# Norms in the query bank, six x buffers and VectorE sums in an attention and feed-forward layer on eight cores

## The chip, the cores and the metric
The kernel runs on all eight cores of one Trainium2 chip, each with its own part of the work and no exchange between them. The time is that of the slowest core, in microseconds (us), as the device measures it. The kernel before takes 1582.65 us, the median of 3 runs (1582.0 to 1583.83).

## The reference, cut to what matters
```python
def _L0_attn_ref(x, w_aq, w_ak, w_av, w_ao):      # B,T,M = 4,2048,2048; G,H,D = 4,4,128
    q = einsum('bim,ghmd->bghid', x, w_aq); k = einsum('bim,gmd->bgid', x, w_ak)
    v = einsum('bim,gmd->bgid', x, w_av)
    q, k = _rope(q), _rope(k)
    s = einsum('bghij', q * D**-0.25, k * D**-0.25) - 1e30 * (i < j)
    p = softmax(s)
    return einsum('bghij,bgjd->bghid' then 'bghid,ghdm->bim', p, v, w_ao)
x = x + _L0_attn_ref(_layernorm(x), w_aq, w_ak, w_av, w_ao)
h = _layernorm(x)                                  # feed-forward, HID = 5632, integer weights
x = x + down(silu(gate(h)) * up(h))
```
Sixteen query heads share four groups of keys and values. Two cores take one batch element: each computes keys and values for all 2048 rows, and queries, attention and feed-forward for 1024 rows of its own.

## The kernel before
Each engine has its own written list of instructions; semaphores alone order them against each other. An engine runs its list strictly in order, so the place of a wait in a list decides what is held up behind it.

Stage A normalises the 16 tiles of x (128 rows each), transposes them and makes keys and values. `stage_a` writes the order out once and every engine fills it with its own part: T(t) is tile t's transposition (16 matmuls against the identity, TensorE L310), K(c,g) the keys of four tiles for group g (16 matmuls of 128x512, L330), V(t) the values of a tile (L345), Q(n) the first queries, N(0) their norms. The order is T(0) to T(3), then for c and g: K(c,g), T(4(c+1)+g), V(4(c-1)+g). On VectorE, `norm_x` takes the row statistics (4 `bn_stats`, L667), and `rope_k` rotates the keys (L693 to L703) and takes the maximum of their squared norms (`max_k`, L708). In `rope_k(c,g)` the statistics of tile 4c+g+6 come first, before the rotation. The squared norms are a matmul of ones with squares (`norms_k`, L318, into bank 6), which waits for the maximum before it. On ScalarE, `apply_x(t)` makes three small steps and writes the normalised tile (L570, three buffers); `evict_xt(t)` copies the transposed tile (L577) and then applies tile t+2.

The x tiles come through four buffers. The loads stand on SyncE's queue: tile t waits until tile t-4 has been applied. The weights stand on GpSimd's queue: the value weights `wv` wait for the second filling of x buffer 1, which is tile 5:
```python
        q.wait_ge(x_in[1], 32)
        for i in range(4):
            q.dma_start(wv[i].ap(), dwv[i]).then_inc(wv_in[i], 16)
```
The head stage walks 192 units U = 12h + u. Half 0 of the queries has units u = 0 to 3, half 1 has u = 4 to 11 with key tiles in the order 0, 7, 1, 6, 2, 5, 3, 4. Each unit holds two key tiles (j = 0, 1). TensorE makes `scores(U)` (L399), then `weighted(U - 2)`: values times exponentials (PV, L421) and the sum of the exponentials over the keys as a matmul with ones into bank 6 (L428). ScalarE takes the exponential of each unit (L627), VectorE multiplies the diagonal part by a mask (L783), in all but units 4, 6, 8 and 10, which lie wholly under the diagonal and are 512 wide. Between the units stand blocks of the next head's query matmuls (L362, bank 7, `QBLOCKS`, u = 0 to 7). ScalarE copies the queries of a half (L601) at u = 4 (half a) and u = 8 (half b), GpSimd squares them (L273), VectorE rotates them in parts (`part_q` 0 to 3: L693, L695, L698, L703): half a at u = 4 to 6, half b at u = 8 (part 0), 9 (parts 1 and 2) and 10 (part 3). At u = 10 TensorE makes both norms of the next head (L378) into a pair of score banks, VectorE takes one maximum over both (L753) at u = 11, and a chain of small steps over VectorE and ScalarE gives the bias that the next head's first exponential needs. Since the norms use score banks, `score_banks` shifts the parity of units, and scores(0) waits for the maximum, scores(1) and scores(11) for the exponential of the unit just before.

Behind the heads come the output projection (L463), the second normalisation and the feed-forward part (L495, L526).

Of the kernel before, what the change touches and what calls it, by code (L numbers as in the profile page):

```python
# [14 lines left out]
NT = 16  # L15
# [22 lines left out]
def stage_a(T, K, V, Q, N):  # L38


    for t in range(4):
        T(t)
    for c in range(4):
        for g in range(G):
            K(c, g)
            if c < 3:
                T(4 * (c + 1) + g)
            if c:
                V(4 * (c - 1) + g)
    V(12)  # L50
    Q(0)
    V(13)
    Q(1)
    V(14)
    N(0)
    V(15)

# [16 lines left out]
def score_banks(U):  # L74


    h, u = U // NH, U % NH
    return 2 * ((13 * h + u + (u == 11 and h + 1 < HEADS)) % 2)


def norm_banks(h):

    return 2 * ((13 * (h - 1) + 11) % 2) if h else 2


def build():
# [45 lines left out]
    xst = [at(f"a_xst{i}", (32, 40, 144, 152)[i], [128, M], F32) for i in range(4)]  # L132
# [10 lines left out]
    t2 = at("a_t2", 178, [128, 512], F32)  # L143
    lnz = [at(f"a_lnz{i}", 184 + 2 * i, [128, 512], F32) for i in range(2)]
# [25 lines left out]
    def bankb(b):  # L170
# [4 lines left out]
    x_in = sems(nc, "x_in0", "x_in1", "x_in2", "x_in3")  # L175
# [10 lines left out]
    s_mm, exp_done, mask_done, pvz_mm, lnz_done, rz_done, o_done = sems(  # L186
        nc, "s_mm", "exp_done", "mask_done", "pvz_mm", "lnz_done", "rz_done",
# [15 lines left out]
    def sync(y):  # L203
        def x_load(t):
            if t >= 4:
                y.wait_ge(xln_done, t - 3)
            y.dma_start(xst[t % 4].ap(), dx[t * 128:(t + 1) * 128, :]).then_inc(x_in[t % 4], 16)
# [48 lines left out]
    def gpsimd(q):  # L256
# [12 lines left out]
        for h in range(HEADS):  # L269
            for n in (2 * h, 2 * h + 1):  # L270
                q.wait_ge(qcp_done, n + 1)
                q.wait_ge(n2q_mm, h)
                q.tensor_tensor(sqq[n % 2].ap(), qraw[n % 2].ap(), qraw[n % 2].ap(),  # L273
                                ALU.mult).then_inc(sqq_done, 1)
            q.wait_ge(q_mm, 2 * h + 2)
            if h + 3 < HEADS:
                q.dma_start(wq[h % 3].ap(), dwq[h + 3]).then_inc(wq_in[h % 3], 16)
            if h == 0:
                q.wait_ge(v_mm, NT)
                q.wait_ge(k_mm, 4 * G)  # L280
            if h < 12:
                q.dma_start(wo[h].ap(), dwo[h]).then_inc(wo_in0, 16)
# [19 lines left out]
    def tensor(e):  # L302
# [65 lines left out]
        def norms_q(h):  # L368

            e.wait_ge(sqq_done, 2 * h + 2)  # L370
            if h:
                e.wait_ge(exp_done, NH * (h - 1) + 10)
            else:
                e.wait_ge(kr_step, 64)
                e.wait_ge(sqk_done, 16)
            b = norm_banks(h)
            for half in range(2):
                mm = e.matmul(bank(b + half), ones.ap(), sqq[half].ap(), start=True, stop=True)  # L378
            mm.then_inc(n2q_mm, 1)

        def scores(U):
# [15 lines left out]
            b = score_banks(U)  # L397
            for j in range(2):
                mm = e.matmul(bank(b + j)[:, c0:512],  # L399
# [6 lines left out]
        def weighted(U):  # L406
# [20 lines left out]
            for j in range(2):  # L427
                mm = e.matmul(bank(6)[:, c0:512], ones.ap(),  # L428
                              PT[U % 4].ap()[:, j * 512 + c0:(j + 1) * 512],
                              start=(first and j == 0), stop=(last and j == 1))  # L430
# [5 lines left out]
        for U in range(NU + 2):  # L436
# [5 lines left out]
            if h + 1 < HEADS:  # L442
# [3 lines left out]
                if u == 10:  # L446
                    norms_q(h + 1)
# [20 lines left out]
        def transpose_x2(k):  # L468
            e.wait_ge(x2n_done, k + 1)
            if k == 0:  # L470
                e.wait_ge(lnz_done, NQ)
                e.wait_ge(qcp_done, NQ)
# [76 lines left out]
    def scalar(s):  # L549
# [15 lines left out]
        def apply_x(t):  # L565
# [4 lines left out]
            s.activation(xln[t % 3].ap(), xst[t % 4].ap(), AF.Identity, bias=r[:, 2:3],  # L570
                         scale=r[:, 1:2]).then_inc(xln_done, 1)

        def evict_xt(t):
# [6 lines left out]
            if t + 2 < NT:  # L580
                apply_x(t + 2)

# [33 lines left out]
        for U in range(NU + 2):  # L616
# [3 lines left out]
            if U < NU:  # L620
# [3 lines left out]
                if U >= 4:  # L624
# [3 lines left out]
                             bank(score_banks(U), 2).rearrange("p (j q) -> p j q", j=2)[:, :, c0:512],  # L628
# [34 lines left out]
    def vector(v):  # L663
# [16 lines left out]
        def norm_x(t):  # L680
            v.wait_ge(x_in[t % 4], 16 * (t // 4 + 1))
            if t >= 3:
                v.wait_ge(xln_done, t - 2)
            for i in range(4):
                stats(xst[t % 4].ap(), t, i, bn_step)
# [29 lines left out]
        def rope_k(c, g):  # L715
            if c < 3 and 4 * c + g + 6 < NT:
                norm_x(4 * c + g + 6)
# [9 lines left out]
            if i:  # L727
                max_k(i - 1)

# [20 lines left out]
        def max_q(h):  # L750
            v.wait_ge(n2q_mm, h + 1)
            qm = qmx.ap()[:, (h % 2) * 8:(h % 2) * 8 + 8]
            v.tensor_reduce(qm[:, 0:2], bank(norm_banks(h), 2).rearrange("p (j q) -> p j q", j=2),  # L753
                            AX.X, ALU.max).then_inc(qmax_done, 1)
            if h == 0:
                v.wait_ge(k2_step, 2)
            v.wait_ge(qmax_done, h + 1)
# [19 lines left out]
        def mask_diagonal(U):  # L777
            h, u, half, kp, c0 = unit(U)
            both = PT[U % 4].ap().rearrange("p (j q) -> p j q", j=2)
            if half == 0 or kp >= 4:  # L780
# [3 lines left out]
                                ALU.mult).then_inc(mask_done, 1)  # L784

# [6 lines left out]
        for U in range(NU + 2):  # L792
            h, u = U // NH, U % NH
            if h + 1 < HEADS and u == 11:
                max_q(h + 1)
            if U < NU:
                mask_diagonal(U)
# [173 lines left out]
```

## Time and profile before
| | |
|---|---|
| median of 3 runs | 1582.65 us |
| the profiled execution: time, span of its slowest core (core 3) | 1574.39 us, 1572.3 us |
| spans of the eight cores | 1568.3 to 1572.3 us |
| mean granted TensorE clock | 0.993 to 0.995 of full speed |
| busy: TensorE, VectorE, ScalarE, GpSimd | 94%, 33%, 26%, 9% |
| stage A, heads, the rest (core 3) | to 198.5, to about 533, to 1572.3 us |

The profile is of one execution, on its slowest core. A row of the timeline gives the start, the duration, the engine, the line of the code and, in brackets, the idle time before it with what ended it. Consecutive matmuls overlap: one of 128x512 is shown with 379 ns, while a chain of them advances by some 216 ns each.

### The profile page before, as it was taken

What the parts mean: (1) busy time and instruction counts of PE and PEld (TensorE: products, weight loads), DVE (VectorE), ACT (ScalarE), POOL (GpSimd) and SP (SyncE); (2) the same over time, 40 slices, a digit from 0 to 9 for tenths busy, and PEclk for the clock granted to TensorE, in tenths of its full rate; (3) what the DMA queues carried; (4) which work ended last, traced back from release to release, by engine and by line L of the source; (5) the groups of instructions that cost most, each with busy time, mean ns of one, the idle gap of its engine ahead of it and who ended that gap; (6) DMA issues with size and microseconds to landing.
All of it is one profiled execution on the core that took longest, in us unless ns stands there. A gap on an engine that the chain in (4) does not pass through costs nothing.

```text
span 1572.3 us, 19500 instructions; the slowest of 8 cores (1568.3 to 1572.3 us)
## 1 busy us (share of the span) xinstructions
PE 1484.2 (94%) x7344; PEld 693.4 (44%) x7344; DVE 514.3 (33%) x835; ACT 416.5 (26%) x542; POOL 141.2 (9%) x208
## 2 busy tenths in 40 slices
PE   1599999999999899999999999999999999999998
PEld 1245444444444444444444444444444444444443
DVE  3585445555555344311111111111111112221312
ACT  5565166666676433300000000000000000000000
POOL 0000021212211100000000000000001000100000
PEclk9889999999999999999999999999999999999999
DMA  9932023323210964264454444444445235757672
GB/s 245 240 109 41 4 51 55 54 55 54 40 29 1 172 203 153 98 138 70 79 81 71 77 80 74 74 81 77 71 81 88 46 54 101 154 116 147 129 131 67
DMA packets 40121, 145.08 MB, mean 92 GB/s; under 512 B 4960, under 2 KB 5088, under 8 KB 35808
## 3 DMA queue, kind: packets, MB, share of 16 engines
q0 software_dynamic: 24768, 90.19, 34.6%
q1 hardware_dynamic: 15264, 53.66, 10.8%
q8 instruction: 61, 1.00, 0.3%
q14 instruction: 28, 0.23, 0.1%
HBM read 217.23 MB, written 16.78 MB: 149 GB/s over the span
## 4 chain that ended last, share of the span: by engine, by line
PE 84%; DVE 5%; ACT 5%; DMA 4%; issue 2%; ACTq 0%; DVEq 0%; SPq 0%
PE ps L495 39%; PE ps L526 19%; PE ps L362 6%; PE ps L463 6%; DMA a_xst<-x_kv 4%; PE ps L345 4%; ACT a_PT L627 3%; PE ps L330 3%; PE ps L399 2%; PE ps L421 2%; PE ps L428 2%; DVE s_qmx L753 1%; DMA c_xo<-x_kv 1%; DVE a_t L698 1%; DVE a_t L695 1%
## 5 line engine op out<-in xcount | busy, mean ns | idle before, releaser
L495 PE MATMUL ps<-c_x2T,d_wt 128*128 128x512 bf16 x2816 | 608.1, 379 | 1.7 <-ACT c_x2T L651 1.7
L495 PEld LDWEIGHTS ps<-c_x2T,d_wt 128*128 128x128 bf16 x2816 | 275.5, 98 | 333.9 <-issue 1.9
L526 PE MATMUL ps<-e_wd,d_gu 128*128 128x512 bf16 x1408 | 304.1, 379 | 1.6 <-DVE d_gu L851 1.6
L851 DVE SCALAR_TENSOR_TENSOR d_gu<-ps,s_sut,d_gsil 128x1024 bf16<-128x1024 f32 x44 | 56.5, 1284 | 502.7 <-PE ps L495 502.7
L526 PEld LDWEIGHTS ps<-e_wd,d_gu 128*128 128x128 bf16 x1408 | 137.7, 98 | 168.0 <-issue 2.1
L660 ACT ACTIVATE d_gsil<-ps,s_sgt 128x1024 f32<-128x1024 f32 x44 | 49.1, 1117 | 545.1 <-PE ps L495 545.1
L627 ACT ACTIVATE a_PT<-ps,s_nbq 128x1024 bf16<-128x1024 f32 x192 | 172.3, 903 | 63.1 <-PE ps L399 53.3
L362 PE MATMUL ps<-a_xlT,a_wq 128*128 128x512 bf16 x512 | 130.3, 379 | 0.0
L399 PE MATMUL ps<-a_qT,a_KT 128*128 128x512 bf16 (+3 forms) x384 | 93.5, 325 | 27.4 <-DVE s_qmx L753 20.8
L463 PE MATMUL ps<-a_wo,a_oT 128*128 128x512 bf16 x512 | 111.8, 379 | 0.0
L291 POOL DMA_DIRECT2D d_wt<-w_gu x88 | 47.0, 537 | 646.9 <-PE ps L495 619.7
L844 DVE TENSOR_SCALAR e_wd<-e_wd 128x2048 bf16<-128x2048 bf16 x44 | 30.3, 695 | 199.9 <-DMA e_wd<-w_d 199.9
L421 PE MATMUL ps<-a_PT,a_VT 128*128 128x512 bf16 (+3 forms) x384 | 93.6, 325 | 0.3 <-DVE a_PT L783 0.3
L428 PE MATMUL ps<-a_PT,s_ones 128*128 128x512 bf16 (+3 forms) x384 | 93.7, 326 | 0.1
L273 POOL TENSOR_TENSOR a_sqq<-a_qraw 128x512 bf16<-128x512 f32 x32 | 48.7, 1522 | 308.6 <-ACT a_qraw L601 308.6
L463 PEld LDWEIGHTS ps<-a_wo,a_oT 128*128 128x128 bf16 x512 | 49.8, 98 | 58.8
L330 PE MATMUL ps<-a_xlT,a_wk 128*128 128x512 bf16 x256 | 64.0, 407 | 11.7 <-ACT a_xlT L577 10.1
L362 PEld LDWEIGHTS ps<-a_xlT,a_wq 128*128 128x128 bf16 x512 | 47.8, 98 | 49.5 <-issue 3.1
L399 PEld LDWEIGHTS ps<-a_qT,a_KT 128*128 128x128 bf16 x384 | 33.2, 97 | 80.1 <-issue 48.2
L783 DVE TENSOR_TENSOR a_PT<-a_PT,s_mask 128x256 bf16<-128x256 bf16 x128 | 37.3, 292 | 91.3 <-ACT a_PT L627 90.5
L345 PE MATMUL ps<-a_wv,a_xlT 128*128 128x512 bf16 x256 | 57.7, 379 | 0.0
L821 DVE TENSOR_SCALAR d_wt<-d_wt 128x2048 bf16<-128x2048 bf16 x88 | 56.7, 686 | 0.0
(63 smaller groups left out, 789.4 us busy)
## 6 DMA issues: line engine op xcount, KB each, us to landing
d_wt<-w_gu POOLq DMA_DIRECT2D x88, 512.0 KB, 5.2
e_wd<-w_d POOLq DMA_DIRECT2D x44, 512.0 KB, 5.6
a_xst<-x_kv SPq DMA_DIRECT2D x16, 1024.0 KB, 17.8
a_wq<-w_q POOLq DMA_DIRECT2D x16, 512.0 KB, 6.2
a_wo<-w_o POOLq DMA_DIRECT2D x16, 512.0 KB, 8.7
c_xo<-x_kv SPq DMA_DIRECT2D x8, 1024.0 KB, 7.8
r_buf<-c_rt SPq DMA_DIRECT2D x8, 1024.0 KB, 4.7
e_rsl<-r_buf SPq DMA_DIRECT2D x32, 256.0 KB, 8.0
```

Source lines behind the costliest of these rows:

```text
L330: mm = e.matmul(bank(2 + i % 2), wk[g].ap()[:, mc * 128:(mc + 1) * 128], xlT[c].ap()[:, mc * 512:(mc + 1) * 512], start=(mc == 0), stop=(m ...
L345: mm = e.matmul(bank(4 + t % 2), xlT[c].ap()[:, mc * 512 + j * 128:mc * 512 + (j + 1) * 128], wv[mc // 4].ap()[:, (mc % 4) * 512:(mc % 4 + ...
L362: mm = e.matmul(bank(7), wq[h % 3].ap()[:, mc * 128:(mc + 1) * 128], xlT[c].ap()[:, mc * 512:(mc + 1) * 512], start=(mc == 0), stop=(mc == ...
L399: mm = e.matmul(bank(b + j)[:, c0:512], KT.ap()[:, g * T + j * 1024 + kp * 128: g * T + j * 1024 + (kp + 1) * 128], qT[h % 2].ap()[:, half ...
L421: e.matmul(bank(4 + half)[:, c0:512], VT.ap()[:, (8 * j + kp) * 512 + g * 128:(8 * j + kp) * 512 + (g + 1) * 128], PT[U % 4].ap()[:, j * 5 ...
L428: mm = e.matmul(bank(6)[:, c0:512], ones.ap(), PT[U % 4].ap()[:, j * 512 + c0:(j + 1) * 512], start=(first and j == 0), stop=(last and j = ...
L463: mm = e.matmul(bank(n % 6), oT.ap()[:, h * 1024 + k * 128:h * 1024 + (k + 1) * 128], wo[h].ap()[:, p * 512:(p + 1) * 512], start=(h == 0) ...
L495: mm = e.matmul(bank(b0 + p), wt[(2 * hc + w) % 8].ap()[:, mc * 128:(mc + 1) * 128], x2T.ap()[:, mc * 1024 + p * 512:mc * 1024 + (p + 1) * ...
L526: return e.matmul(bank(t), guT[hc].ap()[:, t * 128:(t + 1) * 128], wd[i % 5].ap()[:, hh * 512:(hh + 1) * 512], start=(hc == 0), stop=(hc = ...
L627: s.activation(PT[U % 4].ap().rearrange("p (j q) -> p j q", j=2)[:, :, c0:512], bank(score_banks(U), 2).rearrange("p (j q) -> p j q", j=2) ...
L821: v.tensor_scalar(wt[i % 8].ap(), wt[i % 8].ap(), -128.0, None, ALU.add).then_inc(deq_done, 1)
L851: v.scalar_tensor_tensor(guT[hc].ap(), bank(6 if hc % 2 else 2, 2), sut.ap()[:, hc:hc + 1], gsil[hc % 2].ap(), ALU.mult, ALU.mult).then_in ...
```

## The change
Four things are changed.

1. The norms of the next head's queries go to bank 7, where the queries were, one half at a time: half a at u = 9, half b at u = 10. VectorE takes a maximum for each, at the head of its list for u = 10 and u = 11. The second norm waits for the first maximum, the next query block for the second one. The scores alternate plainly between the two pairs of banks, and no scores wait for a maximum any more.
2. Six x buffers: tiles 0 to 5 have one each, tiles 6 to 9 and so on go through buffers 0 to 3. Buffers 4 and 5 lie where the last quarter of the transposed x comes later. ScalarE applies tiles 0 to 4 as before and tile t+1 after T(t) from then on. VectorE takes the statistics at the end of `rope_k`.
3. The wait before the value weights is the same line, but the second filling of buffer 1 is now tile 7.
4. In units 4, 6, 8 and 10 VectorE adds the two key tiles of exponentials into `psm`, and TensorE makes one ones-matmul on it instead of two. The add stands where the mask would, first in the unit ahead of `part_q`.

```diff
+def x_place(t):
+    if t < 6:
+        return t, 1, None
+    return (t - 6) % 4, (t - 6) // 4 + 2, t - 6 if t < 10 else t - 4
@@ stage_a
     V(15)
+    N(1)
@@ sync
-            if t >= 4:
-                y.wait_ge(xln_done, t - 3)
-            y.dma_start(xst[t % 4].ap(), ...).then_inc(x_in[t % 4], 16)
+            i, _, held = x_place(t)
+            if held is not None:
+                y.wait_ge(xln_done, held + 1)
+            y.dma_start(xst[i].ap(), ...).then_inc(x_in[i], 16)
@@ queries
-                if n:
+                if c:
                     e.wait_ge(qcp_done, n)
+                elif n:
+                    e.wait_ge(qmax_done, n)
@@ norms_q
+        def norms_q(n):
+            e.wait_ge(sqq_done, n + 1)
+            if n % 2:
+                e.wait_ge(qmax_done, n)
             else:
-                e.wait_ge(kr_step, 64)
-                e.wait_ge(sqk_done, 16)
-            b = norm_banks(h)
-            for half in range(2):
-                mm = e.matmul(bank(b + half), ones.ap(), sqq[half].ap(), start=True, stop=True)
-            mm.then_inc(n2q_mm, 1)
+                e.wait_ge(qcp_done, n + 2)
+            e.matmul(bank(7), ones.ap(), sqq[n % 2].ap(), start=True, stop=True).then_inc(n2q_mm, 1)
@@ scores
             elif U == 1:
-                e.wait_ge(qmax_done, 1)
-            elif u == 0:
-                e.wait_ge(qmax_done, h + 1)
-            elif u == 1 or (u == 11 and h + 1 < HEADS):
-                e.wait_ge(exp_done, U)
+                e.wait_ge(sqk_done, 16)
             else:
                 e.wait_ge(exp_done, U - 1)
-                mm = e.matmul(bank(b + j)[:, c0:512], ...
+                mm = e.matmul(bank(2 * (U % 2) + j)[:, c0:512], ...
@@ weighted
-            for j in range(2):
-                mm = e.matmul(bank(6)[:, c0:512], ones.ap(), PT[U % 4] ..., )
+            if half == 1 and kp < 4:
+                e.wait_ge(psm_done, 4 * h + kp + 1)
+                mm = e.matmul(bank(6), ones.ap(), psm[kp % 2].ap(), start=first, stop=last)
+            else:
+                for j in range(2):
+                    mm = e.matmul(bank(6)[:, c0:512], ones.ap(), PT[U % 4] ..., )
@@ tensor, head loop
-                if u == 10:
-                    norms_q(h + 1)
+                if u in (9, 10):
+                    norms_q(2 * h + 2 + (u == 10))
@@ evict_xt
-            if t + 2 < NT:
+            if t < 3:
                 apply_x(t + 2)
+            elif 4 <= t < NT - 1:
+                apply_x(t + 1)
@@ rope_k
-            if c < 3 and 4 * c + g + 6 < NT:
-                norm_x(4 * c + g + 6)
...
                 max_k(i - 1)
+            if c < 3 and 4 * c + g + 6 < NT:
+                norm_x(4 * c + g + 6)
@@ max_q
+            v.wait_ge(n2q_mm, n + 1)
+            v.tensor_reduce(qm[:, n % 2:n % 2 + 1], bank(7), AX.X, ALU.max).then_inc(qmax_done, 1)
+            if n % 2 == 0:
+                return
@@ mask_or_sum
+            else:
+                v.wait_ge(exp_done, U + 1)
+                if U >= 8:
+                    v.wait_ge(pvz_mm, U - 3)
+                v.tensor_tensor(psm[kp % 2].ap(), both[:, 0, :], both[:, 1, :],
+                                ALU.add).then_inc(psm_done, 1)
@@ vector, head loop
-            if h + 1 < HEADS and u == 11:
-                max_q(h + 1)
+            if h + 1 < HEADS and u in (10, 11):
+                max_q(2 * h + 2 + (u == 11))
@@ gpsimd
-                q.wait_ge(n2q_mm, h)
+                if h:
+                    q.wait_ge(n2q_mm, n - 1)
```

## Rows read from the trace of the kernel before
**Rows 1.** Stretches of core 3: length, engines' busy time, clock, DMA share, GB/s

```profile
88.25:198.50 110.25, 110.25 (x607) 53.93 (x606) 63.81 (x103) 48.64 (x69) 4.73 (x6) 1.00 0.18 43
198.50:517.00 318.50, 293.58 (x1590) 142.52 (x1588) 170.19 (x315) 218.60 (x301) 63.22 (x62) 1.00 0.23 42
```
**Rows 2.** The chain that ended last: start, us, what

```profile
40.06 31.65 DMA a_xst<-x_kv
```
**Rows 3.** Timeline of stage A, 41 to 97 us

```profile
41.94 5.72 PE L330 MATMUL ps<-a_xlT,a_wk 128*128 128x512 bf16 x16 [10.14 <-ACT a_xlT L577]
...
48.25 1.93 ACT L577 COPY a_xlT<-ps 128x1024 bf16<-128x1024 bf16 x2
...
51.20 2.10 ACT L570 ACTIVATE a_xln<-a_xst,s_rst 128x2048 bf16<-128x2048 f32 x1
...
71.87 2.47 DVE L667 BATCH_NORM_STATS2 s_bn<-a_xst 128x6 f32<-128x512 f32 x4 [13.29 <-DMA a_xst<-x_kv]
...
78.67 0.59 PE L318 MATMUL ps<-a_sqk,s_ones 128*128 128x512 bf16 x1 [13.52 <-DVE s_kmx L708]
...
82.49 5.93 PE L330 MATMUL ps<-a_xlT,a_wk 128*128 128x512 bf16 x16 [1.52 <-DVE a_t L693]
...
92.81 3.62 PE L330 MATMUL ps<-a_xlT,a_wk 128*128 128x512 bf16 x16
```
**Rows 4.** DMA queues, 42 to 60 us (packets, MB, share); then the value weights' loads

```profile
q0 software_dynamic: 474, 1.74, 60.5%
q1 hardware_dynamic: 469, 2.09, 40.9%
...
DMA to landing us min/median/max: 14.8/22.3/27.4
```
**Rows 5.** Timeline, the maximum over q in the first and last such head

```profile
217.06 1.22 DVE L753 TENSOR_REDUCE s_qmx<-ps 128x2 f32<-128x1024 f32 x1
...
514.73 1.22 DVE L753 TENSOR_REDUCE s_qmx<-ps 128x2 f32<-128x1024 f32 x1
```
**Rows 6.** Timeline of a steady head's end, 403 to 415 us

```profile
403.09 0.59 PE L399 MATMUL ps<-a_qT,a_KT 128*128 128x512 bf16 x2
...
403.94 3.13 ACT L627 ACTIVATE a_PT<-ps,s_nbq 128x1024 bf16<-128x1024 f32 x3
...
404.21 0.69 DVE L693 TENSOR_TENSOR a_t<-a_qraw,a_cos 128x512 f32<-128x512 f32 x1 [0.81 <-ACT a_qraw L601]
404.24 1.56 POOL L273 TENSOR_TENSOR a_sqq<-a_qraw 128x512 bf16<-128x512 f32 x1 [5.27 <-ACT a_qraw L601]
...
409.84 0.59 PE L399 MATMUL ps<-a_qT,a_KT 128*128 128x512 bf16 x2 [1.39 <-DVE s_qmx L753]
...
414.37 0.49 PE L399 MATMUL ps<-a_qT,a_KT 128*128 128x384 bf16 x2
```
**Rows 7.** Timeline of core 3: matmuls after an idle TensorE

```profile
58.73 0.38 PE L318 MATMUL ps<-a_sqk,s_ones 128*128 128x512 bf16 x1 [2.16 <-DVE s_kmx L708]
...
59.85 5.30 PE L330 MATMUL ps<-a_xlT,a_wk 128*128 128x512 bf16 x16
```
**Rows 8.** Timeline of core 5, the same place

```profile
57.55 0.38 PE L318 MATMUL ps<-a_sqk,s_ones 128*128 128x512 bf16 x1 [1.59 <-DVE s_kmx L708]
...
58.67 3.62 PE L330 MATMUL ps<-a_xlT,a_wk 128*128 128x512 bf16 x16
```
**Rows 9.** VectorE operations by form: busy and mean ns, then min/median/max ns

```profile
L708 DVE TENSOR_REDUCE s_kmx<-ps 128x1 f32<-128x512 f32 x16 | 10.9, 684 | 3.0 <-PE ps L318 3.0
...
L753 DVE TENSOR_REDUCE s_qmx<-ps 128x2 f32<-128x1024 f32 x3 | 3.7, 1219 | 0.0
...
L783 DVE TENSOR_TENSOR a_PT<-a_PT,s_mask 128x256 bf16<-128x256 bf16 x20 | 5.8, 292 | 14.6 <-ACT a_PT L627 14.5
...
L695 DVE TENSOR_TENSOR a_t<-a_qraw,a_sin x32: 685/687/1415, 187.2 to 512.6; 64x512 f32<-64x512 f32 x32
```
**Rows 10.** Timeline of the last head's first units

```profile
519.00 0.47 ACT L627 ACTIVATE a_PT<-ps,s_nbq 128x256 bf16<-128x256 f32 x1 [0.57 <-PE ps L399]
```

More of the change, by code:

```diff
@@ L131, in build @@
     wv = [at(f"a_wv{i}", 16 + 4 * i, [128, 4 * 512], BF16) for i in range(4)]
-    xst = [at(f"a_xst{i}", (32, 40, 144, 152)[i], [128, M], F32) for i in range(4)]
+    xst = [at(f"a_xst{i}", (32, 40, 144, 152, 96, 104)[i], [128, M], F32) for i in range(6)]
     xln = [at(f"a_xln{i}", 190 + 4 * i, [128, M], BF16) for i in range(3)]
@@ L143, in build @@
     t2 = at("a_t2", 178, [128, 512], F32)
+    psm = [at(f"a_psm{i}", 190 + i, [128, 512], BF16) for i in range(2)]
     lnz = [at(f"a_lnz{i}", 184 + 2 * i, [128, 512], F32) for i in range(2)]
@@ L174, in build @@
         nc, "const_in", "tab_in", "tab2_in", "sc_in", "eps_done")
-    x_in = sems(nc, "x_in0", "x_in1", "x_in2", "x_in3")
+    x_in = sems(nc, *(f"x_in{i}" for i in range(6)))
     wk_in = sems(nc, *(f"wk_in{g}" for g in range(G)))
@@ L389, in scores @@
             elif U == 1:
[L390 to L394 removed]
+                e.wait_ge(sqk_done, 16)
             else:
                 e.wait_ge(exp_done, U - 1)
[L397 removed]
             for j in range(2):
[L399 removed]
+                mm = e.matmul(bank(2 * (U % 2) + j)[:, c0:512],
                               KT.ap()[:, g * T + j * 1024 + kp * 128:
@@ L426, in weighted @@
                 e.wait_ge(lnz_done, hf)
-            for j in range(2):
-                mm = e.matmul(bank(6)[:, c0:512], ones.ap(),
-                              PT[U % 4].ap()[:, j * 512 + c0:(j + 1) * 512],
-                              start=(first and j == 0), stop=(last and j == 1))
+            if half == 1 and kp < 4:
[3 more added lines that the diff above has]
+                for j in range(2):
+                    mm = e.matmul(bank(6)[:, c0:512], ones.ap(),
+                                  PT[U % 4].ap()[:, j * 512 + c0:(j + 1) * 512],
+                                  start=(first and j == 0), stop=(last and j == 1))
             mm.then_inc(pvz_mm, 1)
@@ L569, in apply_x @@
             r = rst.ap()[:, (t % 3) * 4:(t % 3) * 4 + 4]
-            s.activation(xln[t % 3].ap(), xst[t % 4].ap(), AF.Identity, bias=r[:, 2:3],
+            s.activation(xln[t % 3].ap(), xst[x_place(t)[0]].ap(), AF.Identity, bias=r[:, 2:3],
                          scale=r[:, 1:2]).then_inc(xln_done, 1)
@@ L680, in norm_x @@
         def norm_x(t):
-            v.wait_ge(x_in[t % 4], 16 * (t // 4 + 1))
+            buf, fills, _ = x_place(t)
+            v.wait_ge(x_in[buf], 16 * fills)
             if t >= 3:
@@ L775, in vector, with mask_or_sum @@
         bias_q(0)
-        def mask_diagonal(U):
+        def mask_or_sum(U):
             h, u, half, kp, c0 = unit(U)
@@ L793, in vector @@
             h, u = U // NH, U % NH
-            if h + 1 < HEADS and u == 11:
-                max_q(h + 1)
+            if h + 1 < HEADS and u in (10, 11):
+                max_q(2 * h + 2 + (u == 11))
             if U < NU:
-                mask_diagonal(U)
+                mask_or_sum(U)
             if U >= 2 and (U - 2) % NH in (3, 11):
```

29 lines of the change are left out of this document (9 added, 20 removed).

## The prediction
> **What bounds the kernel now.** I read first the span by stages, then each touched stage at the wait that ends last. From 198.50 to 517.00 us the sixteen heads run, and TensorE is busy 293.58 of 318.50 us; from 88.25 to 198.50 it has no idle time at all [rows 1]. So whatever is won before 88 us is carried unchanged through the rest of stage A, and in the heads only a shorter chain through TensorE counts. The change touches nothing behind the heads.
>
> The start: the chain of waits holds one transfer of 31.65 us, x tile 8, issued at 40.06 and landed at 71.8 [rows 2]. VectorE sits 13.29 us for it at 71.87. It stands there inside `rope_k(0, 2)` ahead of that slot's rotation and maximum, so TensorE's `norms_k(2)` waits 13.52 us until 78.67, though it has nothing to do with tile 8. K(1,0) starts at 82.49 and K(1,1) at 92.81 [rows 3]. While the value weights are under way (42 to 60 us), their queue q0 takes 60.5% of the DMA engines and the x queue q1 40.9% [rows 4].
>
> A steady head: read its last units, from scores(8) at 403.09. The period from one scores(8) to the next is 21.26 us (the maximum over q repeats at 217.06 and, fourteen heads later, 514.73) [rows 5, 6]. TensorE's stalls in it are 1.39 us for `max_q` ahead of the next head's scores(0) at 409.84, a shorter one before scores(11), and small ones for exponentials. Its work in columns: scores, PV and sums 27,648, queries 16,384, norms 1,024, together 45,056, or 18.8 us at 2.4 GHz (a chain of 16 matmuls of 512 advances 3.45 us). The other 2.5 us are stalls.
>
> **Start, step by step.** Up to K(0,1) at 48.39 nothing moves: T(3)'s eviction stands behind the normalising of tile 4 in both orders, and the SP queue has a backlog from the beginning, so that an earlier issue of x4 and x5 brings them no forward. Then ScalarE normalises tile t+1 only after T(t): from one T to the next are some 0.7 us until the eviction starts, 1.93 for it, 1.02 for three small steps (50.18 to 51.20), 2.10 for the application and 0.15 to TensorE [rows 3], 5.9 us. That is slower than today's pace of the first tiles. It gives T(5) at 53.5, T(6) at 59.4, T(7) at 65.3, its eviction at 68.0, and so K(1,0) at 68.0 instead of 82.49. VectorE keeps pace: rotation 2.9, maximum 0.7, statistics 2.9 us a slot.
>
> Tile 8 must be in at 67.1 us to be used at 73.4. Ahead of it on its queue lies what lay there before, but the weights now start at about 48 us, when tile 7 is in. I put x8 at 66. Latest is 71.8, as before; then the statistics, the rotation and maximum behind them and so T(8) come 5 us later. x9 follows it by one transfer, 74 to 75, which T(9) at 81.5 can bear. The weights took 14.8 to 27.4 us from issue to landing [rows 4]; from 48 the last is in between 70 and 77 us, and V(0) wants it at 77.
>
> K(1,0) will run partly at half clock: TensorE does only norms and transposes for about 3.8 us before it. K(0,3) on core 3 took 5.30 us after such a stretch, where core 5's took 3.62, and K(1,0) itself took 5.93 [rows 3, 7, 8]. So K(1,0) ends at 73.3, T(8) runs, V(0) 74.4 to 77.9, K(1,1) starts at 77.85 against 92.81: **15.0 us**. Bounds: 9.7 with x8 at 71.8; 16.8 with K(1,0) at full clock. From there a T has 8.0 us to the next and needs 5.9, so applying one tile ahead costs nothing; were that cover gone (a slot under 5.9), each of some ten tiles would add the difference. The later xln_done for wq's loads is covered by 50 us of stage A.
>
> **The head, step by step.** Removed: four 128x512 matmuls, 0.86 us of TensorE. Added on VectorE: four adds of 128x512 bf16. The mask's 256 bf16 elements take 0.292 us, f32 tensor operations of 512 elements 0.69 [rows 6]; the two maxima (512 in 0.684, 1024 in 1.219) put the slope at 0.535 us per 512 and 0.15 fixed [rows 9]. The mask then runs at twice that slope (0.15 + 0.13), and the add takes 0.15 + 0.27 = **0.42 us**. Bounds 0.29 and 0.69.
>
> The place of the adds matters more. `mask_or_sum(8)` stands ahead of `part_q(0, b)`, which ran at 404.21 while exp(8) (403.94 to 405.06) was still at work [rows 6]. Now it waits. With scores(8) at 403.09 again:
> exp(8) ends 405.06; GpSimd's square runs from 404.24, and a VectorE operation that starts under one waits for its end (part 1 took up to 1415 ns instead of 687 [rows 9]), so the add runs 405.27 to 405.70; part 0 to 406.42; mask(9) to 406.74; parts 1 and 2 to 408.18; the first maximum, 0.68, to 408.88. TensorE has done scores(10) and the sum of unit 8 by 406.28 and stands before the second norm, which wants this maximum, until 409.03: 2.75 us idle.
>
> The rows show this lock only for f32 operations; no mask multiplication in them starts under a square. If bf16 adds don't take part, the add begins at 405.15 and a head gains 0.12 us more. The Trainium skill, in "SBUF — State Buffer" (under SBUF: two separate sides), has it that the pair of ports which VectorE shares with GpSimd is held for a whole instruction, also against a VectorE operation with two SBUF inputs, and that the one which starts second blocks. That speaks against an add just behind the square; by it the sum is the one above, without it 1.8 us better over 15 heads.
>
> Then without a gap norm 0.22, scores(11) 0.43, weighted(9) 0.64, scores(0) 0.43, weighted(10) 0.65, query block 0.86, scores(1) 0.11, weighted(11) 0.86, block 1.08: scores(2) at 414.31, against 414.37 now [rows 6]. The second maximum ends at 410.76, the bias at 411.97 and exp(0) at 413.24, in time for scores(2). Only unit 4's lost sum (0.22) shortens the way to the next scores(8): 424.07, a period of 20.98. **Gain 0.28 us a head, 4.2 over 15.** So of 2.5 us of stalls and 0.86 of matmuls nearly all goes into the new wait for the first maximum. Bounds: add at 0.69, gain 0; add at 0.29 and no lock, 0.53 a head.
>
> Hidden: unit 4's add and part 0 behind it come 1.5 us later, but unit 6's add still ends 0.7 us before the mask of unit 7 is wanted; its cover is the query blocks. The single norm of each pair goes in at u = 9 with its square long done. The prologue gives away 0.3 us, since the second maximum of head 0 comes after V(15). Head 15 has no queries: scores(1) no longer waits for exp(0), and ScalarE loses the 0.57 us before exp(1) [rows 10]: 0.6 won.
>
> **Sum.** 15.0 + 4.2 + 0.6 - 0.3 = 19.5 us. The profiled execution took 1574.4 us (span 1572.3) and would take 1554.9; the median of the timed runs is 8.3 us above it, and I take the same difference off: 1582.65 - 19.5 = **1563 us**.
>
> **Rivals.**
> 1. *The clock falls in the heads, and the kernel is slower.* On core 3, 2.16 us without a matmul and then transposes were followed by 5.30 us for K(0,3), at half clock to 63.2; on core 5, 1.59 us and the same transposes by 3.62 [rows 7, 8]. My new gap is 2.75 us, the old longest 1.39. For it: the gap is longer than both. Against: dense matmuls stand on both sides, no transposes. A fall costs 8 matmuls at 0.427 instead of 0.216, 1.7 us. The change is slower than before from 12 falls in 15 heads; in all 15, 25.5 - 19.5 = +6: 1589. Chance 0.05. A few falls, with the next rival's losses, 0.15: 1568 to 1581.
> 2. *Tile 8 is no earlier* because the weights' 60% share is laid wholly before it. The start then gives 9.7 us: 1568. The queue's row speaks for a share of it, the later trigger against. With this, chance 0.12.
> 3. *The first maximum isn't what the head waits for*, and stalls and matmuls both go: a period of about 18.8 to 19.5 us, 1.8 to 2.5 a head, 1582.65 - 15.3 - 27 to 37: 1530 to 1540. The written order of VectorE speaks against it. 0.03. Half of it (the a-half shortens, or the lock doesn't bite) with a start at full clock: 1550 to 1557, 0.08.
> 4. *The start gives nothing*, because V(0) must wait for weights that start 9 us later. They would have to land after 90 us, 42 us behind their issue, where the slowest took 27.4 [rows 4]. Together with unforeseen waits: no change, 0.02.
> My own case has 0.55, with a range of 1557 to 1568.
>
> **Range and chances.** 1553 to 1574 leaves out rival 3's far end and a part of its near one, rival 1, rival 4 and half of the few falls, some 0.18. This kernel's measurement can tell about 0.2%, 3.2 us. Of the few falls 0.02 ends above 1579.5. Faster 0.91, same 0.04, slower 0.05.
>
> **What would show it.** K(1,1) at 77 to 79 us, no wait of VectorE above 3 us for x8, and TensorE without idle time from there. Distance of two maxima over q in equal places 21.0 us; in each head one wait of the second norm matmul for VectorE's maximum of 2.5 to 3 us; `psm` adds of 0.42 us, one of them just behind the square. Granted clock 1.00 through the heads. Wrong makes it a period under 20.5 or above 21.3, a clock below 1.00 in the heads, or K(1,1) after 83.

## The result and the profile after

The changed kernel takes 1569.41 us, the median of 4 runs (1565.94 to 1569.97), beside 1582.65 us for the kernel before on the same chip: a ratio of 0.9911, 95% interval 0.9891 to 0.993, or 13.2 us less. The prediction said 1563 us, 19.5 us less. Some executions of every kernel are slow ones, in which one die shows a lower clock; the times given for kernels are medians of the fast ones. The profiled execution took 1565.94 us, 8.45 us less than the one of before.

The sum can be laid out by stages. Before, core 3 was the slowest, now it is core 5. Start of the first scores: 198.8 us before, 189.2 after (-9.6). Sixteen heads, from the first scores to the first projection matmul: 334.8 and 330.3 (-4.5). Projection: 118.0 and 120.0 (+2.0). Gate and up: 612.3 in both. Down, to the end: 308.4 and 312.5 (+4.1). Together -8.0 us, which is the difference of the spans, 1572.3 and 1564.3. So two gains are to be explained (the start and the heads) and one loss, which stands where the change touches nothing. The stretches of core 5 (the columns are the same as in [rows 1]; the last two rows are parts of the projection and of the gate and up stage):

```profile
core 5: us, PE busy (x) PEld busy (x) DVE busy (x) ACT busy (x) POOL busy (x), PEclk, DMA share, GB/s
0.00:88.00 88.00, 43.74 (x279) 23.98 (x280) 47.85 (x92) 50.46 (x67) 4.58 (x12) 0.95 0.91 241
88.00:192.00 104.00, 103.49 (x553) 49.80 (x552) 60.59 (x100) 46.00 (x68) 4.74 (x7) 1.00 0.19 42
192.00:522.00 330.00, 292.17 (x1600) 146.33 (x1598) 184.87 (x404) 226.26 (x316) 47.60 (x61) 0.99 0.28 49
522.00:1564.00 1042.00, 1034.60 (x4854) 470.96 (x4851) 230.93 (x320) 88.81 (x93) 68.21 (x128) 0.99 0.51 99
...
524.00:540.00 16.00, 16.00 (x68) 6.92 (x67) 6.94 (x12) 1.47 (x4) 0.61 (x2) 0.89 1.03 227
...
1320.00:1332.00 12.00, 12.00 (x50) 5.11 (x49) 8.31 (x13) 0.00 (x0) 1.05 (x2) 0.86 0.89 252
```

Of the last two rows: TensorE has no idle time at all in them, yet its clock was granted at 0.89 and 0.86. Cores 4 to 7 of this execution show such stretches behind the heads, cores 0 to 3 do not. In a profile of the same kernel on another chip (below, changed_again) the same two stretches of core 5 stand at 1.00 with 76 and 57 matmuls instead of 68 and 50. In all four runs of the change on this chip the slowest core is one of cores 4 to 7, at a mean clock of 0.987 to 0.990, and the kernel before took 1582.0 to 1583.8 us on it, where it takes 1572.3 to 1575.1 us (medians) on the three chips of the experiments. So the 6 us that the stretches cost here go with the chip, and the kernel alone doesn't bring them. What does stays open.

**The start.** Two cores of one execution tell two stories. This is TensorE's timeline of core 3, the fastest (1550.5 us), with the slot that [rows 3] show of before:

```profile
63.37 1.05 PE L309 MATMUL ps<-s_ident,a_xln 128*128 128x128 bf16 x16 [0.45 <-ACT a_xln L567]
66.35 6.50 PE L329 MATMUL ps<-a_xlT,a_wk 128*128 128x512 bf16 x16 [1.93 <-DVE a_t L693]
72.68 0.38 PE L317 MATMUL ps<-a_sqk,s_ones 128*128 128x512 bf16 x1
72.90 1.06 PE L309 MATMUL ps<-s_ident,a_xln 128*128 128x128 bf16 x16
73.79 3.69 PE L344 MATMUL ps<-a_wv,a_xlT 128*128 128x512 bf16 x16
77.32 3.62 PE L329 MATMUL ps<-a_xlT,a_wk 128*128 128x512 bf16 x16
```

K(1,0) starts at 66.35 and runs at half clock, V(0) comes at 73.79, K(1,1) at 77.32 instead of 92.81. The prediction has 68.0, 74.4 and 77.85. K(1,0) came 1.7 us earlier than that and took 6.50 us where 5.3 were allowed, so that K(1,1) agrees to half a microsecond is in part luck. And core 5, the slowest:

```profile
57.86 1.05 PE L309 MATMUL ps<-s_ident,a_xln 128*128 128x128 bf16 x16 [0.89 <-ACT a_xln L567]
...
63.85 1.05 PE L309 MATMUL ps<-s_ident,a_xln 128*128 128x128 bf16 x16 [0.53 <-ACT a_xln L567]
66.83 3.61 PE L329 MATMUL ps<-a_xlT,a_wk 128*128 128x512 bf16 x16 [1.93 <-DVE a_t L693]
...
71.39 1.89 PE L344 MATMUL ps<-a_wv,a_xlT 128*128 128x512 bf16 x8
74.14 1.02 PE L344 MATMUL ps<-a_wv,a_xlT 128*128 128x512 bf16 x4 [0.85 <-DMA a_wv<-w_v]
80.06 1.86 PE L344 MATMUL ps<-a_wv,a_xlT 128*128 128x512 bf16 x4 [4.90 <-DMA a_wv<-w_v]
81.72 5.09 PE L329 MATMUL ps<-a_xlT,a_wk 128*128 128x512 bf16 x16
```

K(1,0) ran at full clock here, so V(0) wanted its first weights at 71.4 and its last at 75. The last piece came at 79.9, and behind that gap K(1,1) took 5.09 us instead of 3.62. The chain of waits between 40 and 90 us holds the piece:

```profile
18.82 29.83 DMA a_xst<-x_kv
48.65 0.02 issue
...
49.17 1.55 POOL a_wv L262 x3
50.73 29.20 DMA a_wv<-w_v
79.93 0.14 issue
80.06 1.86 PE ps L344 x4
```

V(0) waits 3.1 to 5.9 us on five of the eight cores and nothing on three. The three (0, 3 and 7) are those on which K(1,0) took 6.4 to 6.5 us, at half clock; on the other five it took 3.6 us. So the time that K(1,0) saves at full clock is spent waiting for the weights. Over all cores the first scores stand at 186.85 us in the mean (183.3 to 191.7), where they stood at 196.85 (194.9 to 198.8): 10.0 us won, but with the cores twice as far apart, and the slowest core counts.

**A steady head.** The end of head 1 on core 5 (heads count from 0), to be laid beside [rows 6]; the scores of unit 8 start at 223.22:

```profile
223.22 0.59 PE L392 MATMUL ps<-a_qT,a_KT 128*128 128x512 bf16 x2
...
224.07 3.12 ACT L626 ACTIVATE a_PT<-ps,s_nbq 128x1024 bf16<-128x1024 f32 x3
...
224.37 1.04 POOL L272 TENSOR_TENSOR a_sqq<-a_qraw 128x512 bf16<-128x512 f32 x1 [5.57 <-ACT a_qraw L600]
...
225.36 0.42 DVE L791 TENSOR_TENSOR a_psm<-a_PT 128x512 bf16<-128x512 bf16 x1 [1.83 <-PE ps L425]
225.70 0.68 DVE L693 TENSOR_TENSOR a_t<-a_qraw,a_cos 128x512 f32<-128x512 f32 x1
...
226.30 0.28 DVE L785 TENSOR_TENSOR a_PT<-a_PT,s_mask 128x256 bf16<-128x256 bf16 x1
226.62 0.69 DVE L695 TENSOR_TENSOR a_t<-a_qraw,a_sin 64x512 f32<-64x512 f32 x1
227.34 0.69 DVE L698 TENSOR_TENSOR a_t<-a_qraw,a_sin 64x512 f32<-64x512 f32 x1
228.05 0.69 DVE L754 TENSOR_REDUCE s_qmx<-ps 128x1 f32<-128x512 f32 x1
...
228.89 0.38 PE L377 MATMUL ps<-a_sqq,s_ones 128*128 128x512 bf16 x1 [2.32 <-DVE s_qmx L754]
```

VectorE goes add, part 0, mask, parts 1 and 2, maximum, and TensorE stands 2.32 us before the second norm until that maximum is done. The add waits for exp(8), the first of the three at 224.07, which ends at 225.19 (the row names L425, but the sum that the code waits for was done long before). It starts 0.17 us behind that end and takes its 0.42 us, so the square, which ends at 225.41, costs it nothing here. The waits of TensorE from 200 to 480 us are this one alone (total, times, longest):

```profile
PE ps L377 <- DVE s_qmx L754: 32.5, 14, 2.3
```

Equal places repeat every 20.72 us instead of 21.26, with exceptions: twice the distance between the maxima of core 5 is 22.40. This is one of them, first by the granted clock, then by the matmuls:

```profile
334.00:336.00 2.00, 2.00 (x6) 0.76 (x5) 0.72 (x4) 1.49 (x4) 0.00 (x0) 0.50 1.05 207
...
332.65 0.38 PE L377 MATMUL ps<-a_sqq,s_ones 128*128 128x512 bf16 x1 [2.32 <-DVE s_qmx L754]
...
334.00 1.06 PE L392 MATMUL ps<-a_qT,a_KT 128*128 128x512 bf16 x2
334.86 1.06 PE L414 MATMUL ps<-a_PT,a_VT 128*128 128x512 bf16 x2
```

A pair of 512-wide matmuls takes 1.06 us instead of 0.59, some 1.3 us after the wait of 2.32 us has ended, with dense matmuls between: granted clock 0.50, which is 1.2 GHz. Each fall costs 1.68 us. Every core has two or three of them behind its fifteen such waits; before there was none.

### The profile page after: what moved, and what is told of

It reads as the page before. It is cut to its first block, busy times and chain, and to the rows that moved or that the text cites. A ratio compares the mean times of both kernels' runs of the same rounds, so it can differ in the third digit from the quotient of the medians.

```text
span 1564.3 us, 19685 instructions; the slowest of 8 cores (1550.5 to 1564.3 us)
## 1 busy us (share of the span) xinstructions
PE 1474.0 (94%) x7280; PEld 691.1 (44%) x7280; DVE 524.2 (34%) x915; ACT 411.5 (26%) x542; POOL 125.1 (8%) x208
## 4 chain that ended last, share of the span: by engine, by line
PE 88%; DMA 4%; DVE 3%; ACT 2%; issue 2%; SPq 0%; DVEq 0%; POOL 0%; ACTq 0%; POOLq 0%
PE ps L492 39%; PE ps L523 20%; PE ps L460 7%; PE ps L363 7%; PE ps L344 3%; PE ps L414 3%; PE ps L392 3%; PE ps L329 3%; DMA a_xst<-x_kv 2%; PE ps L425 2%; DMA a_wv<-w_v 2%; ACT a_PT L626 2%; DVE s_qmx L754 1%; DVE a_t L698 1%; DVE a_t L695 1%
## 5 line engine op out<-in xcount | busy, mean ns | idle before, releaser
L523 PE MATMUL ps<-e_wd,d_gu 128*128 128x512 bf16 x1408 | 308.1, 383 | 1.6 <-DVE d_gu L859 1.6
L272 POOL TENSOR_TENSOR a_sqq<-a_qraw 128x512 bf16<-128x512 f32 x32 | 33.2, 1037 | 311.7 <-ACT a_qraw L600 311.7
L425 PE MATMUL ps<-a_PT,s_ones 128*128 128x512 bf16 (+3 forms) x256 | 55.8, 300 | 0.0
```

Of the source, the lines that this page charges most:

```text
L425: mm = e.matmul(bank(6)[:, c0:512], ones.ap(), PT[U % 4].ap()[:, j * 512 + c0:(j + 1) * 512], start=(first and j == 0), stop=(last and j = ...
L523: return e.matmul(bank(t), guT[hc].ap()[:, t * 128:(t + 1) * 128], wd[i % 5].ap()[:, hh * 512:(hh + 1) * 512], start=(hc == 0), stop=(hc = ...
```

## The experiments

All were timed beside the kernel before. Lengths of stages are given as the mean of the eight cores where nothing else is said.

### The start by itself

The kernel before with the six buffers, `x_place`, and the orders of `apply_x` and `norm_x` that belong to them; norms, maxima and sums as before.

```diff
+        if t < 3: apply_x(t + 2)
+        elif 4 <= t < NT - 1: apply_x(t + 1)
...
+            i, _, held = x_place(t)
```

> The heads are those of before; only stage A is changed (six x buffers, tile t+1 applied after T(t), statistics behind the rotation, value weights after tile 7). Theory: the start is worth what the changed kernel's traces show between the first matmul on keys and the first scores, 10 us in the mean of the cores (4 to 15.5 by core), and it adds to what the heads give. So 9 to 12 us under before, heads at a period of 21.26 us, and V(0) waits 3 to 6 us for the value weights on most cores. Rival: the start's gain is lost again in the heads or behind them (clock, transfers that collide), so that less than 5 us remains.

1564.86 us, ratio 0.9953 (0.9939 to 0.9966): 7.4 us less. Heads 334.7 us, as before. V(0) waits 0.6 to 5.6 us for its weights on all eight cores, most for the last piece (on core 7, from 60 to 90 us):

```profile
PE ps L353 <- DMA a_wv<-w_v: 5.5, 2, 4.4
PE ps L338 <- DVE a_t L704: 1.9, 1, 1.9
```

The first scores come at 186.9, 9.9 us earlier in the mean, but the slowest core's at 190.7, only 8.1 us before the 198.8 of the kernel before. So the start does most of what the change does, and less than the 9 to 12 us expected, because the cores spread. How much of it the six buffers bring, and how much the two new orders, was not separated.

### The change without the sums

TensorE makes both ones-matmuls in units 4, 6, 8 and 10 again, VectorE adds nothing.

```diff
-            if half == 1 and kp < 4:
-                e.wait_ge(psm_done, ...); mm = e.matmul(bank(6), ones.ap(), psm[kp % 2].ap(), ...)
-            else:
+            for j in range(2): mm = e.matmul(bank(6)..., PT[U % 4]..., ...)
```

> The changed kernel without VectorE's sums: two ones-matmuls in all units again. Theory (VectorE's list from unit 8 to the first maximum sets the head, not TensorE): part 0 of half b no longer stands behind exp(8), but mask(9) waits for exp(9) anyway, so the second norm comes only 0.1 us earlier; of the four matmuls given back, two lie in the stall and two (units 4 and 10) on the path, 0.43 us. Period 21.0 us against 20.72, some 4 to 5 us slower than the changed kernel. Rival (the four matmuls count in full): period 21.6, 13 us slower. Second rival (the sums are what makes the stall): period under 20.7, faster than the changed kernel.

1562.91 us, ratio 0.9937 (0.9922 to 0.9952). The period is 21.01 us, as expected, the wait for the maximum 1.8 to 1.9, no clock falls. Heads 331.4 us against 330.3 for the whole change: four matmuls fewer per head save 0.29 us of a head and, after the falls that come with them, 1.1 us of the stage, not the 4 to 5 us expected. VectorE's row that the add displaces is of interest too (end of head 1, core 3):

```profile
226.84 0.69 DVE L689 TENSOR_TENSOR a_t<-a_qraw,a_cos 128x512 f32<-128x512 f32 x1 [0.81 <-ACT a_qraw L596]
226.87 1.56 POOL L272 TENSOR_TENSOR a_sqq<-a_qraw 128x512 bf16<-128x512 f32 x1 [5.27 <-ACT a_qraw L596]
```

Here part 0 and the square start together, and the square takes 1.56 us; in the change the square starts alone and takes 1.04. That is the lock of the prediction, and the add ahead of part 0 takes VectorE out of it.

### The first maximum one unit earlier

```diff
-            if h + 1 < HEADS and u in (10, 11):
-                max_q(2 * h + 2 + (u == 11))
+            if h + 1 < HEADS and u == 11:
+                max_q(2 * h + 3)
...
                 elif u == 9:
+                    max_q(a)
                     part_q(1, b)
```

> The changed kernel with the first maximum over q moved on VectorE from the head of u = 10 to u = 9, behind the mask and ahead of parts 1 and 2; nothing else. Theory: the second norm waits for this maximum, behind part 1 and part 2 (1.44 us). It comes 1.4 us earlier, the stall of 2.3 us becomes 0.9, and the period falls from 20.72 to 19.3 to 19.7 (exp(0), whose bias comes no earlier, then limits scores(2)). No clock falls are left in the heads (each is 1.68 us now). Together 17 to 23 us under the changed kernel. Rival: the bias chain, the second maximum behind all of VectorE's list, sets the head; then the stall reappears before scores(2) and the period stays above 20.4.

1546.29 us, ratio 0.9833 (0.982 to 0.9846). Only the first maximum moves, ahead of parts 1 and 2 of the rotation. Period 19.88 us, above the 19.3 to 19.7 expected, heads 315 to 316. No clock fall follows a wait for a maximum; three cores fall once in the last head, for 1.0 us, behind two waits of 0.98 and 0.91 us for a mask and an exponential. What TensorE waits for from 200 to 480 us:

```profile
PE ps L377 <- DVE s_qmx L754: 10.7, 14, 0.8
PE ps L363 <- DVE s_qmx L754: 7.8, 14, 0.6
```

The wait for the first maximum shrinks by 1.56 us; 0.56 of it comes back one step later, where the query block wants the second maximum.

### The value weights behind tile 5, or behind tile 6

```diff
-        q.wait_ge(x_in[1], 32)
+        q.wait_ge(x_in[5], 16)      # wv_after_x5
+        q.wait_ge(x_in[0], 32)      # wv_after_x6
```

> The changed kernel with the value weights let go after tile 5 (as in the kernel before) instead of tile 7. Theory: the DMA engines are full until about 75 us in either order, so what V(0) gains (its wait of 3 to 6 us for the last weights goes) tile 8 loses: it lands near 72, T(8) comes at 78 to 79 and K(1,1) at about 83, against 78 to 84 now. Within 3 us of the changed kernel. Rival: the later weights were the mistake, tile 8 is early enough anyway, and the kernel gains the whole wait, 4 us.

> The changed kernel with the value weights let go after tile 6. Theory: the bytes wanted before V(0) and T(9) are the same in any order; between tile 5 (no wait of V(0), first V(0) at 76.6, scores at 186.5) and tile 7 (V(0) at 73.3 but 3 to 6 us of waits, scores at 186.9) there is nothing to find: first scores at 185.5 to 187 in the mean, V(0) waits 0 to 3 us, within 2 us of the changed kernel. Rival: both waits vanish in between and the first scores come at 183 to 184, 3 us faster.

Behind tile 5: 1561.51 us, ratio 0.9929 (0.9917 to 0.9941). Behind tile 6: 1563.01 us, ratio 0.9926 (0.9914 to 0.9938). V(0) waits on no core in either. But it does not start earlier than it used to end its wait: at 76.6 and 77.7 us in the mean, against 73.3 plus 3.0 of waiting in the change. The first scores stand at 186.5 and 188.0, against 186.85. What V(0) no longer waits for, VectorE waits for, as before the change, only less long (1.8 to 6.1 us by core behind tile 5, where it was 10.1 to 13.3; core 2, 60 to 82 us):

```profile
70.23 2.47 DVE L666 BATCH_NORM_STATS2 s_bn<-a_xst 128x6 f32<-128x512 f32 x4 [6.07 <-DMA a_xst<-x_kv]
...
77.02 0.58 PE L317 MATMUL ps<-a_sqk,s_ones 128*128 128x512 bf16 x1 [5.30 <-DVE s_kmx L708]
```

### The change itself, on another chip

> The changed kernel itself, unaltered, to stand beside the others on the same chip. Theory: the start ends 10 us earlier (mean of the cores), 8 to 9 on the slowest core; the heads take 330.3 us instead of 334.8; behind them nothing changes if no clock of 0.81 appears there. So 11 to 13 us under before. Rival: the 0.81 stretches behind the heads, seen on cores 4 to 7 in the first profile of the changed kernel, belong to the change; then those cores lose up to 6 us again and it is 7 to 9 us under before.

1563.48 us, ratio 0.993 (0.9917 to 0.9942): 10.9 us less than before, with a first-scores mean of 188.7, heads of 330.7, and no stretch of lower clock behind the heads. The ratio is that of wv_after_x5 and wv_after_x6: in time the place of the weights' wait can't be told apart. The mean of the first scores, too, moves more between two executions of the same start (186.85 and 188.7) than with that place on one chip (188.7 here, 188.0 behind tile 6).

### The add of unit 8 behind part 0

```diff
-                mask_or_sum(U)
+                if not (u == 8 and h + 1 < HEADS): mask_or_sum(U)
...
                 elif u == 8:
                     part_q(0, b)
+                    mask_or_sum(U)
```

> The changed kernel with unit 8's sum behind part 0 of half b, as the prediction wished it. The prediction's reasoning: the sum ahead of part 0 is what costs, some 0.7 us a head, so the period falls to about 20.0 and 10 us are won. Theory now: mask(9) follows part 0 and waits for exp(9) in any case (2.87 us behind scores(8)), so only 0.1 us a head comes back: period 20.6, 1.5 to 2 us faster than the changed kernel.

1560.90 us, ratio 0.9905 (0.9888 to 0.9922). The period is 20.54 us, heads 324.3 to 327.6 with none to two falls, against 330.3. So the order that the prediction called the important one is worth 0.18 us a head. The rows (core 2, scores of unit 8 at 228.19):

```profile
229.31 0.69 DVE L693 TENSOR_TENSOR a_t<-a_qraw,a_cos 128x512 f32<-128x512 f32 x1 [0.81 <-ACT a_qraw L600]
229.34 1.56 POOL L272 TENSOR_TENSOR a_sqq<-a_qraw 128x512 bf16<-128x512 f32 x1 [5.57 <-ACT a_qraw L600]
...
230.32 0.85 DVE L791 TENSOR_TENSOR a_psm<-a_PT 128x512 bf16<-128x512 bf16 x1 [0.32 <-PE ps L425]
...
231.10 0.28 DVE L785 TENSOR_TENSOR a_PT<-a_PT,s_mask 128x256 bf16<-128x256 bf16 x1
```

Part 0 holds up the square, and then the square holds up the add: 0.85 us instead of 0.42. The bf16 add takes part in the lock after all, which the rows of before couldn't show. The Trainium skill's page "SBUF — State Buffer" (SBUF: two separate sides) says that whoever starts first keeps the shared ports for a whole instruction; the first three rows agree.

But the lock isn't what keeps the gain small. The mask of unit 9 starts 2.91 us behind scores(8) here and 3.08 in the change, and that difference is the 0.18 us of the period. It waits for exp(9), which ends at 2.76. In no_sums, where no add stands ahead of it at all, it starts at 2.94, 0.10 us behind an exp(9) that ends at 2.84. So some 0.2 us is all that moving the add could bring, as the expectation had it, and the lock took at most 0.05 of that.

### The maxima ahead of the rotation

```diff
-            if h + 1 < HEADS and u in (10, 11): max_q(2 * h + 2 + (u == 11))
+            if h + 1 < HEADS and u == 9: max_q(2 * h + 2)
...
+                elif u == 9:  part_q(0, b)
+                elif u == 10: max_q(b)
+                elif u == 11: bias_q(h + 1); part_q(1, b); part_q(2, b); part_q(3, b)
```

The value weights stand behind tile 5 in it.

> The heads' list on VectorE written by urgency, and the value weights after tile 5: first maximum at the head of u = 9 with part 0 behind the mask, second maximum at the end of u = 10, mask, bias and then parts 1 to 3 at u = 11. Theory: nothing of the rotation stands ahead of either maximum. The second norm no longer waits (0.76 us in the run with the early maximum), the query block no longer waits 0.56 us for the second one. TensorE's work is 17.9 us a head; with some 0.6 us of waits left the period is 18.4 to 18.9 instead of 19.88, the heads 297 to 301 us, 25 us faster than the changed kernel plus what it loses to falls: near 1528 on the chip where before takes 1572. Rival: ScalarE's exponentials take over as the limit, period above 19.4.

1524.27 us, ratio 0.9682 (0.9669 to 0.9695), so it beats both kernels, by some 50 and 39 us. Period 18.38 us and heads 292.7, both just under what was expected, no clock falls. The same end of head 1 (core 1), scores of unit 8 at 222.61:

```profile
224.75 0.43 DVE L791 TENSOR_TENSOR a_psm<-a_PT 128x512 bf16<-128x512 bf16 x1 [1.83 <-PE ps L425]
225.09 0.68 DVE L754 TENSOR_REDUCE s_qmx<-ps 128x1 f32<-128x512 f32 x1
...
225.69 0.28 DVE L785 TENSOR_TENSOR a_PT<-a_PT,s_mask 128x256 bf16<-128x256 bf16 x1
225.89 0.69 DVE L693 TENSOR_TENSOR a_t<-a_qraw,a_cos 128x512 f32<-128x512 f32 x1
225.92 0.38 PE L377 MATMUL ps<-a_sqq,s_ones 128*128 128x512 bf16 x1
```

The maximum starts 2.48 us behind those scores instead of 4.83, and the second norm has no idle time before it. Nothing on VectorE was made shorter; the rotation, which the next head wants only at its scores, went behind the maxima, which TensorE wants at once (of its four parts only part 0 still stands ahead of the second maximum).

### What the sums are worth once that wait is gone

max_first with both ones-matmuls and without the adds, and max_first with the value weights behind tile 7 again, on one chip.

> The order of max_first (first maximum as VectorE's first task at u = 9, second at the end of u = 10, the rotation's parts 1 to 3 after it), the value weights behind tile 5, but TensorE makes both ones-matmuls again in units 4, 6, 8 and 10 and VectorE adds nothing. Theory: in the change as it stands the sums were worth only about 0.3 us a head because TensorE gave the saved 0.86 us back at the second norm's wait for the first maximum; in max_first that wait is gone, so the four matmuls cost their full 0.86 us a head: period 18.38 + 0.86 = 19.2 us, heads some 305 to 306 us, the whole 13 us slower than max_first. Rival: VectorE's adds delay something else that then limits max_first too (mask or exponential buffers), and without them the period is only 0.3 us longer, heads about 297 us.

> The order of max_first with the value weights behind tile 7 again, so one edit away from the changed kernel. Heads 292.7 us as in max_first. Theory: V(0) waits 0 to 7 us for the last piece of the value weights, the mean start stays within 1.5 us of max_first's, the slowest core is 0 to 3 us later: ratio between the two within 0.3%. Rival: the start of the value weights behind tile 7 is worth the several us that the prediction gave it, and this kernel is 5 us faster than max_first.

Without the sums: 1535.71 us, ratio 0.9733 (0.968 to 0.9786), heads 302.1 us, period 19.05. The sums are worth 0.67 us a head here, 9.4 us over the stage, where they were worth 0.29 and 1.1 in the change. That is nearer to the theory's 0.86 than to the rival's 0.3, though less than it. A part of what is missing is shown: max_first has 4.1 us of small waits in its heads (2.2 for exponentials, 1.4 for masks), and these shrink to 2.9 (1.4 and 1.0) without the sums, which is 0.07 of the 0.19 us a head. The rest is not explained.

Weights behind tile 7: 1525.83 us, ratio 0.9672 (0.962 to 0.9724), heads 292.65. V(0) waits 0 to 8.9 us for weights, the first scores stand at 189.4 in the mean (186.4 to 192.9) against 188.3 (185.7 to 190.9) in max_first. No gain shows from holding the weights back, and no loss that the time can tell.

## Why the prediction was right, and where it was not

**Direction and range**: right. 1569.41 lies in 1553 to 1574, 6.4 us above the forecast, and "faster" had 0.91. But it lies outside the 1557 to 1568 of the prediction's own case and inside the 1568 to 1581 that it gave to a few clock falls together with losses at the start, at 0.15. Two of its signs of being wrong appeared: a clock below 1.00 in the heads, and K(1,1) after 83 us on core 2 (85.5).

**The start up to V(0)**: the mechanism right. T(5), T(6), T(7) were put at 53.5, 59.4 and 65.3; on core 5 they ran at 51.8, 57.9 and 63.9. K(1,0) was put at 68.0 and came at 66.3 to 69.7. Its length, put at 5.3 us, was 3.6 on five cores and 6.4 to 6.5 on three. Tile 8 held up nobody in the change, so rival 2 (tile 8 no earlier) is out.

**The start's sum, 15.0 us: mis-sized, and this is the main miss.** The step that failed is "V(0) wants it at 77", with weights in between 70 and 77 us. On core 5, where K(1,0) keeps its clock, V(0) wants its last quarter at 75, and the weights were in at 79.9. In the mean the start gave 10.0 us, and 7.1 on the core that was last (first scores at 198.8 and 191.7). Both ends of the step erred in the same direction. The weights were issued at 49.2 to 50.7 us instead of 48, and the last piece took 28 to 30 us on the cores that waited, where the prediction took over 14.8 to 27.4 us [rows 4] from a stretch in which the weights had 60.5% of the DMA engines; from 54 to 76 us they now had 53.8%, beside 48.5% for x. And it counted full clock in K(1,0) as a bonus of 1.8 us, without asking whether the weights would be in for it. Between 44 and 80 us the engines are full (share 0.98 to 1.06 in every 4 us of core 5). So the issue order decides mainly who waits: hold the weights back, and V(0) stands; send them early, and tile 8 is late and VectorE stands (wv_after_x5). The first scores came within 2 us of each other in the mean in all of these. The Trainium skill's page "DMA: Bandwidth & Descriptors" (SWDGE vs HWDGE vs iDMA) says that each DMA engine goes round-robin between the queues of the two kinds; the two shares from 54 to 76 us agree, as both queues move at once.

**The profiled and the timed runs**: the prediction took the 8.3 us between them over. After the change they were 3.5 apart. The profiled run fell by 8.45 us and the median by 13.2, where 19.5 were forecast for both, so 4.8 us of what was gained in the median stand in no stage of the profiles, and why isn't shown.

**The heads, the wait's place**: right. The limit is the first maximum, in all fifteen heads that have this wait and on every core, and most of the old stalls and of the saved matmuls went into it: 2.32 us shown, 2.75 forecast. Rival 3's far end (the maximum isn't the limit) is out.

**The heads, its size: 0.54 us a head instead of 0.28.** The chain from scores(8) to the start of the second norm was put at 5.94 us and took 5.67. Three steps were put too long: behind the bf16 add the next operation starts 0.34 us after it, not 0.43; behind part 0 the mask starts after 0.60, not 0.72; and the add starts at 2.14, not 2.18. The price of the add itself, 0.42 us, was right. The wait for the square, which was to hold the add up, did not show: it starts as soon behind exp(8) as the add of unit 6 does behind its own exponential. In start_only, no_sums and the change the period goes 21.24, 21.01, 20.72: the moved norms are worth 0.23 and the sums 0.29 a head.

**Clock falls**: the part of rival 1 with a few falls came true. They were priced at 1.7 us and cost 1.68; two or three per core took 3.4 to 5 us of the some 8 us that the heads would else have given, which is why the stage as a whole came out at 4.5, beside 4.8 forecast for heads and head 15. That near agreement is of errors against each other: the shorter period (0.54 instead of 0.28 us) and head 15 (1.04 us from its first scores to the projection, 17.45 and 16.41, instead of 0.6) against the falls. In the records the falls go with the wait. Of the 120 such waits of an execution (15 heads, 8 cores), 17 are followed by a fall at 2.32 us (the change), 8 at 2.0 (sum8_late), and none at 1.8 to 1.9 (no_sums) or 0.8 (max_early). The length of one wait isn't all of it: most waits of 2.32 us are followed by no fall, and max_early's three falls in its last head came behind two shorter waits close together.

**"The place of the adds matters more"**: wrong. It put no figure on the other order; sum8_late, which has it for unit 8, won 0.18 us a head (period 20.54), less than the add's own 0.42, since the mask of unit 9 waits for exp(9) in either order. What matters is the rotation ahead of the maxima: moving the first maximum ahead of two parts gives 0.84 us a head, moving both up as max_first does 2.34, with nothing saved on any engine.

**What the first profile's last stages cost** (clock 0.86 to 0.89 with TensorE fully busy, 6 us on core 5) stays open: it was on one die of one chip.

## What to carry to other kernels

An in-order engine's list should be sorted by who waits for each entry: a reduction that another engine needs at once goes ahead of work that is needed units later. Here this was worth 2.3 us a head, four times the 0.54 that the change brought. Work taken off a busy engine is worth only what the next wait leaves of it: the same four matmuls per head gave 1.1 us with the wait in place and 9.4 without it. And where the DMA engines are full, moving one load behind another moves the wait with it; ask for every load that is held back when its reader comes if everything else goes well.

## What the runs showed of the hardware

- A VectorE operation behind a 512-wide bf16 add of 0.42 us starts 0.34 us after that add's start; behind a 512-wide f32 operation of 0.68 to 0.69 us another f32 one starts after 0.72, a bf16 one after 0.60.
- A bf16 add with two SBUF inputs that comes behind a GpSimd square takes 0.85 us instead of 0.42, and a square behind an f32 operation 1.56 instead of 1.04. Which of them starts first changed with the order of the list: the square took 1.04 us (1037 ns in the mean) in the change and in max_first, 1.54 in no_sums.
- Single idle times of 2.0 to 2.3 us amid dense matmuls are followed, in some heads and not in others of the same core (8 and 17 of 120), by some 3 us at 1.2 GHz, at 1.68 us apiece. Two idle times of 0.98 and 0.91 us within 3 us were followed by such a fall, of 1.0 us, on three of eight cores.
- TensorE's granted clock can average 0.86 over 12 us with TensorE 100% busy (core 5), on the four cores of one die, while the same kernel on another chip shows 1.00 there.
